# Score keys and list one-hots as 128 stationary columns, and the list products behind the first down-projection block

**Profile.** How to read it: one execution, slowest core, us unless ns; L and a number is a source line. 1 busy time by engine, 2 the same in 40 slices (tenths; PEclk the granted TensorE clock), 3 DMA queues, 4 the chain that set the end, 5 groups by cost and what they waited for, 6 DMA issues and landing times. The chain is left out here.

```text
span 3990.9 us, 83863 instructions
## 1 busy us (share of the span) xinstructions
PE 3583.6 (90%) x28702; PEld 2316.2 (58%) x28702; DVE 2658.5 (67%) x5608; ACT 2093.4 (52%) x3456; POOL 1759.7 (44%) x1395
## 2 busy tenths in 40 slices
PE   2799999999999999999999992499999999999997
PEld 1466666666666666666666662355555555555554
DVE  3677777777777777777777765755555555554554
ACT  1555555555555555555555543265656656565664
POOL 1234233342333423334233320166667666666766
PEclk9799999999999999999999995599999999999999
DMA  7322323223232232322323107223233332323233
GB/s 136 54 40 45 53 50 52 39 45 53 50 52 40 45 53 50 53 39 45 53 50 53 27 15 190 71 39 65 45 66 58 53 68 45 66 45 66 46 46 45
DMA packets 297487, 219.80 MB, mean 55 GB/s; under 512 B 107846, under 2 KB 284680, under 8 KB 297208
## 3 DMA queue, kind: packets, MB, share of 16 engines
q1 hardware_dynamic: 188562, 155.40, 20.3%
q0 software_dynamic: 107264, 62.29, 10.2%
q10 hardware_dynamic: 1496, 0.01, 0.0%
HBM read 115.76 MB, written 62.74 MB: 45 GB/s over the span
## 5 line engine op out<-in xcount | busy, mean ns | idle before, releaser
L1744 DVE SCALAR_TENSOR_TENSOR hTs<-hTe,scales,hTs 128x456 f16<-128x456 f32 x514 | 322.7, 689 | 447.1 <-ACT hTs L1224 447.1
L1528 DVE TENSOR_TENSOR pr<-pr,bias_t 114x684 f32<-114x684 f32 x512 | 484.0, 966 | 127.9 <-ACT pr L1083 127.9
L1920 POOL DMA_INDIRECT out_dram<-contrib,idx_cur x256 | 525.7, 2053 | 98.4 <-issue 76.8
L1083 ACT ACTIVATE pr<-SC 114x684 f32<-114x684 f32 x512 | 375.4, 748 | 186.4 <-PE SC L480 182.3
L952 PE MATMUL SC<-xgT,ws 128*128 128x456 f16 x2316 | 468.8, 357 | 0.0
L1913 POOL DMA_INDIRECT xg<-xn_rows,idx_cur x264 | 407.5, 1544 | 117.4 <-issue 61.1
L399 PE MATMUL G<-img,w1t 128*128 128x392 f32 x768 | 349.3, 546 | 73.2 <-DMA img<-turned 56.7
L1864 POOL CAST qkp<-qkraw 114x256 f16<-114x256 f32 x128 | 89.3, 722 | 727.1 <-DVE qkraw L1460 727.1
L952 PEld LDWEIGHTS SC<-xgT,ws 128*128 128x128 f16 x2316 | 227.3, 98 | 220.9 <-issue 3.3
L541 PE MATMUL SC<-yT,w1m 128*128 128x456 f16 x1536 | 323.0, 357 | 18.5 <-ACT yT L1119 11.2
L1224 ACT ACTIVATE hTs<-hTe,scales 128x456 f16<-128x456 f32 x514 | 330.7, 670 | 0.0
(11 more groups left out here) (274 smaller groups left out, 7270.0 us busy)
## 6 DMA issues: line engine op xcount, KB each, us to landing
raw<-in_x_dram SPq DMA_DIRECT2D x192, 196.0 KB, 6.3
img<-turned SPq DMA_DIRECT2D x384, 98.0 KB, 2.8
we<-in_L_ffn_W_dram SPq DMA_DIRECT2D x34, 1024.0 KB, 7.7
out_dram<-stage SPq DMA_DIRECT2D x32, 456.0 KB
xn_rows<-stage SPq DMA_DIRECT2D x32, 456.0 KB
xg<-xn_rows,idx_cur POOLq DMA_INDIRECT x264, 3.9
out_dram<-contrib,idx_cur POOLq DMA_INDIRECT x256, 5.5
bias_by_distance<-pr SPq DMA_DIRECT2D x1, 2429.6 KB, 29.7
```

What stands on the lines that cost most here:

```text
L1083: act.activation(pr[g % 4][:, :, :], SC[g % 2][0:T, :, 0:QW], ACT.Exp).then_inc(exp_done, 1)
L1528: dve.tensor_tensor(pr[g % 4][:, :, :], pr[g % 4][:, :, :], bias_t[:, 2 * pair:2 * pair + 2, :], ALU.mult).then_inc(probs_done, 1)
L1744: dve.scalar_tensor_tensor(hTs[:, 1, m, :], hTe[:, m, :], scale_at(scales, 2, e), hTs[:, 0, m, :], ALU.mult, ALU.subtract).then_inc(h_spli ...
L1920: pool.indirect_dma_start(out=out_rows, out_offset=bass.IndirectOffsetOnAxis(ap=idx_cur[k4][:, t:t + 1], axis=0), in_=contrib[k][:, t, :], ...
```

**Old kernel.**

| | before |
|---|---|
| time, median of 3 runs | 3989.81 us (3988.9 to 3994.95) |
| the profiled execution: time / span | 3992.67 us / 3990.9 us |
| mean granted TensorE clock | 0.966 of full speed |
| TensorE matmul busy | 3583.6 us, 90% |
| TensorE weight load busy | 2316.2 us, 58% |
| VectorE busy | 2658.5 us, 67% |
| ScalarE busy | 2093.4 us, 52% |
| GpSimd busy | 1759.7 us, 44% |
| score matmuls in the slice 1000 to 1500 us (two lines) | 34.0 and 24.1 us |
| list matmuls of the expert stage | x1152, 80.2 us |

**Computes.**

```python
# attention (relative bias, causal mask, softmax), then MLP with relu
attn = jnp.einsum('bqhd,bkhd->bhqk', q, k) + bias
...
# experts
N = B * S                                        # 14592
k = max(MIN_CAPACITY, ceil(N * CAPACITY_FACTOR / E))   # 3648
scores = jax.nn.softmax(xt @ Wr, axis=-1)
G, idx = jax.lax.top_k(scores.T, k)
X_in = xt[idx]
h = jax.nn.gelu(jnp.einsum('ekd,edh->ekh', X_in, W1) + b1[:, None, :], approximate=False)
X_e = jnp.einsum('ekh,ehd->ekd', h, W2) + b2[:, None, :]
contrib = (G[..., None] * X_e).reshape(E * k, D)
out = jnp.zeros((N, D), dtype=x.dtype).at[idx.reshape(-1)].add(contrib)
```

**Modification.** The keys of a score matmul become 128 columns wide instead of 114: the operand is read on past the 114 keys into the neighbouring columns of the same tile, and rows 114 to 127 of the product are not read. The one-hot `oh_b` and the zero operand `zero_w` become 128 columns wide too, and VectorE builds the wider one-hot. In each group of the expert stage the list products, with their wait and, once per expert, the clearing of the list, go behind the first down-projection block instead of ahead of it.

```diff
-        oh_b = [s2(f"oh_b{k}", [T, LT, T], BF16) for k in range(2)]
+        oh_b = [s2(f"oh_b{k}", [T, LT, 128], BF16) for k in range(2)]
...
-        zero_w = s2("zero_w", [T, T], BF16)
+        zero_w = s2("zero_w", [T, 128], BF16)
...
-                keys, queries = qkT[rows, b, pair, 0, :], qkT[rows, b, pair, 1, :]
-                pe.matmul(dst[0:T, hh, 0:S], keys[:, 0:T], queries, start=True, stop=True)
-                last = pe.matmul(dst[0:T, hh, S:QW], keys[:, T:S], queries[:, T:S], start=True, stop=True)
+                columns = qkT[rows, b, pair, :, :].rearrange("p s w -> p (s w)")
+                queries = columns[:, S:2 * S]
+                pe.matmul(dst[:, hh, 0:S], columns[:, 0:128], queries, start=True, stop=True)
+                last = pe.matmul(dst[:, hh, S:QW], columns[:, T:T + 128], queries[:, T:S], start=True, stop=True)
...
             def clear_list():
-                pe.matmul(Y[0][0:T, 0:2 * SLOTC], zero_w[:, :], iota_b[:, 0:2 * SLOTC],
+                pe.matmul(Y[0][:, 0:2 * SLOTC], zero_w[:, :], iota_b[:, 0:2 * SLOTC],
...
-                    last = pe.matmul(Y[0][0:T, 0:2 * SLOTC], oh_b[k][:, t, :],
+                    last = pe.matmul(Y[0][:, 0:2 * SLOTC], oh_b[k][:, t, :],
...
                     w1_block(eb, n, m)
+                y_block(eb, n, 0)
                 if last_of_expert:
                     pe.wait_ge(list_done, e + 2)
                     clear_list()
                 list_part(1 - k, n + (GROUPS + 1))
-                y_block(eb, n, 0)
...
-                bs = flat_b[:, bass.ds(n * LT, LT)].unsqueeze(2).to_broadcast([T, LT, T])
+                bs = flat_b[:, bass.ds(n * LT, LT)].unsqueeze(2).to_broadcast([T, LT, 128])
...
-                dve.tensor_tensor(oh_b[k][:, :, :], bs, iota_b[:, 0:T].unsqueeze(1).to_broadcast([T, LT, T]), ALU.is_equal)
+                dve.tensor_tensor(oh_b[k][:, :, :], bs, iota_b[:, :].unsqueeze(1).to_broadcast([T, LT, 128]), ALU.is_equal)
```

**Estimate beforehand.** It took TensorE to bound the attention stage and GpSimd's scatter-gather loop nearly all groups of the expert stage. From 3989.8 us, less 14 for score blocks, plus 2 for wider one-hots, came 3978 us, range 3957 to 3993 us, 8 times in 10.

**Effect.** New time over old: 1.0054, so slower.

| | before | changed |
|---|---|---|
| time, median of 8 runs each | 3994.72 us | 4017.79 us |
| lowest to highest | 3984.2 to 4001.07 us | 4002.86 to 4024.83 us |
| ratio to the kernel before, 95% interval | | 1.0054 [1.0038, 1.007] |
| span of the profiled execution | 3990.9 us | 4010.8 us |
| first gather loop of the expert stage to the last (copies of the index) | 1391.4 us | 1412.1 us |

The changed kernel is slower by 0.54%, some 22 us. GpSimd's copy of an index list (`idx_cur`) opens each pass of its loop of scatter and gather. The stage ahead of the third such copy is as long in both traces (2577.26 and 2576.53 us); the 20.7 us lie behind it.

The account below looks back on a forecast made before the run.

Parts of the forecast that it names:

- What bounds the expert stage: Expert stage: GpSimd's loop of scatter, landing wait and gather paces nearly all 64 groups; faster TensorE only waits longer; stage 0.
- The price of the wider build: VectorE's one-hots, 2048 instead of 1824 elements: roughly 0.25 us each, in full only in eight lists before the first expert, 2 us.
- The gain of the list products: Expert stage: wide loads and later place take 0.3 to 0.6 us from TensorE's group of about 21.4 us; counted as 0.
- The score blocks: Attention stage, TensorE-bound: shorter 64-row key load gives about 30 ns a block, 512 blocks 15 us, 12 to 15 reaching the end.
- the open 0.1 us ahead of a block: Attention stage: six down-projection matmuls are 0.64 us, yet the score block starts 0.75 us after them; counted as narrow keys' load cost.
- The way to a slower end that it named: Expert stage: first down-projection block precedes hidden rows' low parts; 0.25 us in each of 64 groups, key load no shorter: 4006 us.

**Why the prediction was wrong.**

The prediction was 3978 us, with 3957 to 3993 us as its range and 0.09 for slower. The time is 4017.79 us against 3994.72 us, ratio 1.0054 [1.0038, 1.007]. The main cause is that VectorE's one-hots, now 128 columns wide, hold up GpSimd's gathers for 0.23 us longer in most groups of the expert stage. With the build put back to 114 columns, and everything else of the change kept (the narrow build), the kernel takes 3998.72 us, ratio 1.0001 [0.9989, 1.0014]. The later place of the list products is the second condition: with it put back and the wide build kept, the ratio is 1.0012 [0.9998, 1.0026].

**What bounds the expert stage.** The distances between the list products of successive groups tell free groups, which run at TensorE's own pace, from held ones, in which the gathered rows come late, and a few long ones. The prediction said that GpSimd's loop of scatter, landing and gather sets the pace of nearly all 64 groups, and that a faster TensorE would only wait longer for rows. The second half is what happened: TensorE's waits for rows went from 8.0 to 53.6 us. The first half was too strong: before the change, 39 of 63 groups ran at 21.28 us, with TensorE hardly waiting, and 21 were held, at 21.86 us. And it missed why the loop is slow. It took the loop for GpSimd's own and its length for given. In fact a gather that starts during a one-hot with two operands in SBUF ends only when that one is over, in most cases 1.64 us after it: it took 2.70 us instead of 1.2 us before the change, 2.93 us after it. With one-hots of the same 2.28 us but one operand, the gathers average 1.16 us instead of 1.67 us, and the changed kernel takes 3950.52 us; that kernel gives every expert the list of the first. The Trainium skill, page "SBUF — State Buffer", section "Who interferes with whom", says that a VectorE instruction with two SBUF inputs contends with a GpSimd instruction that reads SBUF. The traces agree: 2.70 to 2.93 us with two inputs, 1.13 to 1.16 us with one. The same section infers that such an instruction leaves descriptor generation alone. These gathers, which take their indices from SBUF, were held up, and the measurement decides.

**The price of the wider build: this step failed.** The prediction saw the 0.25 us for each one-hot (0.23 measured), and said that it shows in full only in the eight lists built before the first expert, 2 us. It shows in each held group. By the timeline such a group is a ring: one-hot, held gather, landing, transposes, second down-projection block, the next group's first up-projection block, finished rows, VectorE's products, next one-hot. The first down-projection block and the list products are not in it. So faster list products do not shorten it (21.81 us with the narrow build and the fast list products, 21.86 us before), but a longer one-hot lengthens it, from 21.86 to 22.11 us. Instead of 2 us the wider build cost 13 us by the traces of the changed kernel and of the one with the narrow build (1386.9 and 1373.7 us over 63 groups), and some 21 us by their ratios, 1.0054 and 1.0001. The trace of the narrow build is of an execution 8 us slower than its median, so the size between the two stays open. The width alone on the old kernel costs as well, 4013.56 us, ratio 1.0042 [1.0026, 1.0057], but there mostly by another way: TensorE waits 23.5 us for the one-hots instead of 5.0 us, as the list products stand ahead of the block, and a free group goes from 21.28 to 21.51 us.

**The gain of the list products.** The forecast 0.3 to 0.6 us per group was right in size: a free group went from 21.28 to 20.75 us (64 times the forecast is 19 to 38 us, where it wrote 20 to 35). The prediction counted it as 0, since the loop bounds. The outcome was no gain either, but by another path: 37 groups are held instead of 21. The width is not the reason for that, as 36 are held with the narrow build too; with the list products put back ahead of the block it is 28, and the kernel takes 4001.63 us. The reading is that TensorE reaches the transposes sooner and finds the rows missing more often. Its longer idle times also bring more falls of its clock: 17 us at the lower level in this stage against 10 us before. So the place multiplies the cost of the width; with the narrow build the two together cost nothing that shows in the medians. Over one execution of each: of 63 groups, 20 free at 20.75, 37 held at 22.11 and six long (153.9 us) make 1387 us, against 39 at 21.3, 21 at 21.9 and three long (78.6 us), 1370 us. The narrow build has the six long ones too (153.7 us). The difference, 17 us, is most of the 20 us between the spans.

**The score blocks: mis-sized.** The prediction took 30 ns off each of 512 blocks and let 12 to 15 us reach the end. The load did shrink, from 124 to 93 ns, and the block from 0.29 to 0.26 us. The Trainium skill, page "TensorE: Matmul & The Clock Gate", section "Weight-path perf modes — Fast Weight Load (FWL) and DoubleRow", says that the fast load goes with exactly 128 weights of a type other than FP32. The traces agree, for the keys and for the one-hots (143 to 102 ns on average over the kernel). But sixteen blocks, 0.48 us, took only 0.22 us off an iteration of 71.13 us, 7 us in all; a wait for VectorE before one group of transposes, which grew from 0.22 to 0.29 us, took up part of the rest. And the score matmuls alone brought a ratio of 0.9997 [0.9984, 1.001], with more iterations in which the granted clock falls for 3.4 us, at 1.5 us each. That these falls eat the 7 us is read from one trace of each kernel; what sets them off was not tried. The prediction also took the open 0.1 us ahead of a block for the load. It stayed at 0.1 us: the gain came inside the block.

**The way to a slower end that it named.** The prediction's 4006 us, by the extra 0.25 us in each of 64 groups, came nearer than its forecast. That was in part luck. Its route was the first down-projection block waiting for the hidden rows behind the longer one-hot, and this carries little: the block grew from 4.79 to 4.89 us, which shows in the free groups (20.75 us, and 20.64 us with the narrow build), some 2 us over 20 groups. Its other condition, that the load of the keys gets no shorter, did not hold.

**What to carry to other kernels.**

Where GpSimd issues gathers or scatters, look at the length of the single instructions and at what VectorE runs beside them, before taking the loop's length as given. Here 0.5 us a gather was a collision: without it the changed kernel stood at 0.988 of the kernel before, and not at 1.0054. An instruction that does not stand on an engine's own critical path can stand on another engine's, through what it holds. When an operand is padded for the sake of the reader's speed, let the padding be written once, not each time: that turned 1.0054 into 1.0001 here.

**What the runs showed of the hardware that was not expected.**

A gather caught by a one-hot took 2.70 to 2.93 us instead of 1.13 to 1.18 us. It ended 1.64 us after the one-hot in both kernels, so that it grew by 0.23 us when the one-hot did; the one-hot is followed at once by a second instruction with two operands, and the gather ended 1.04 us after that one. An instruction of equal length with one operand in SBUF and an accumulated sum (2.28 us) did nothing to it: fifteen gathers started during such ones and took 1.13 to 1.16 us. An idle stretch of TensorE of 3.01 us was followed by 3.4 us at the lower clock level. In the attention stage the kernels with slightly shorter iterations (70.91 instead of 71.13 us) showed such falls more often, five to twelve against two or three, although TensorE was never idle there for longer than 0.95 us at a time.
